# A four-layer decoder on one core: first norm in pairs, output norms inside the solve, experts in blocks of 64 rows

### What is the reference?

```python
def _L0_attn_ref(...):          # x is layer-normed; H, DK, DV = 6, 32, 64
    q = causal_dwconv_silu(x @ Wq.T, conv_wq)   # k, v alike; q and k to unit length
    ...
    _, o = jax.lax.scan(step, S0, ...)          # the delta rule; the kernel solves it for all 64 tokens at once
    var = jnp.mean(jnp.square(o.astype(jnp.float32)), axis=-1, keepdims=True)
    o = o * jax.lax.rsqrt(var + NORM_EPS).astype(o.dtype) * norm_w
    o = o * jax.nn.silu(gate)
    return o.reshape(B, T, H * DV) @ Wo.T

def _L2_ffn_ref(x, weight, scale, expert_masks, router_w):   # 32 experts, each row goes to one
    probs = jax.nn.softmax(jnp.einsum('bsd,ed->bse', x, router_w), axis=-1)
    top1_w, top1_idx = jnp.max(probs, axis=-1), jnp.argmax(probs, axis=-1)
    w_scaled = jnp.clip(jnp.round(weight / THRESH), -1.0, 1.0) * scale[:, None]
    ...
        y = jnp.einsum('bsi,oi->bso', x, w_scaled * mask_e)
        out = jnp.where((top1_idx == e_idx)[..., None], y * top1_w[..., None], out)
```

### Which lines change?

There are three parts. In the first, the block of constants and the block of the first layer norm become one: the rows are loaded by four DMAs of two tiles each and normalised pair by pair with the helpers that later stages use, and the loads of the first sublayer are issued inside this block; those of the second are issued after it.

```diff
-def constants(k):
+def beginning(k, scratch, load):
...
-            sp.dma_start(k.x, k.dram["x"].rearrange("b t d -> (b t) d").rearrange("(j p) d -> p j d", p=P)).then_inc(s["x_in"], 16)
-            sp.dma_start(causal, k.dram["const_causal"]).then_inc(s["causal_in"], 16)
...
+            for i in range(NT // 2):
+                sp.dma_start(k.x[:, 2 * i:2 * i + 2, :], rows[:, 2 * i:2 * i + 2, :]).then_inc(s[f"x{i}"], 16)
+            sp.dma_start(scratch, k.dram["const_causal"]).then_inc(s["causal_in"], 16)
+            sp.dma_start(k.rev, k.dram["const_rev"]).then_inc(s["rev_in"], 16)
+            load()
+            sp.wait_ge(s["rev_in"], 16)
...
+            for i in range(NT // 2):
+                dve.wait_ge(s[f"x{i}"], 16)
+                norm_front(k, s, dve, i)
+                if i:
+                    norm_back(k, s, dve, i - 1)
+            norm_back(k, s, dve, NT // 2 - 1)
...
-        start_loads(0)
+        beginning(k, wreg[1][:, W_COLS[1] - NT * SEQ:], lambda: start_loads(0))
...
-                if n == 0:
-                    layernorm(k)
```

```diff
+            def turn_outputs(c):
+                pe.wait_ge(s["og"], 2 * c + 2)
+                if c:
+                    pe.wait_ge(s["ocopied"], 2 * c)
+                for half in range(2):
+                    for j in range(4 * half, 4 * half + 4):
+                        last = nc.tensor.transpose(ps[:, 6 + half, (j % 4) * P:(j % 4 + 1) * P], o_tm[:, j, c * P:(c + 1) * P], k.ident)
+                    last.then_inc(s["oturned"], 1)
...
+                    if not more and l == 3:
+                        turn_outputs(0)
                 if more:
                     turn(m)
+                else:
+                    turn_outputs(1)
...
+                for h in (a, b):
+                    act.wait_ge(s["Os"], h + 1)
+                    nc.scalar.activation(Um[h % 2], o_tm[:, :, h * DV0:(h + 1) * DV0], ACT.Square).then_inc(s["sq"], 1)
...
+                    if pair == 1 and l == 2:
+                        squares(0)
+                        squares(1)
+                    if pair == 1 and l == 3:
+                        means(0)
+                    if pair == 1 and l == 5:
+                        inverses(0)
+                    if pair == 2 and l == 1:
+                        scaled(0)
+                    if pair == 2 and l == 2:
+                        gated(0)
+                        squares(2)
+                        squares(3)
+                        means(1)
+                    if pair == 2 and l == 3:
+                        inverses(1)
+                        scaled(1)
+                    if pair == 2 and l == 4:
+                        gated(1)
+            squares(4)
+            squares(5)
+            means(2)
+            inverses(2)
```

```diff
-BLOCKS = (TOK - 32) // P + 32
+ROWS = 64
+TILES = (TOK + 31 * ROWS + P - 1) // P
+BLOCKS = TILES * P // ROWS
...
-    GROUP, LOADS, STORES, TURNED, WEIGHTS = 3, 4, 3, 3, 4
+    GROUP, LOADS, STORES, TURNED, WEIGHTS = 2, 4, 3, 3, 6
...
-                pe.wait_ge(s["masked"], b + 1)
+                pe.wait_ge(s["masked"], 2 * b + 2)
...
                 for c in range(KC):
-                    last = nc.tensor.matmul(ps[:, 4 + b % 4, 0:D], sortedT[:, b % TURNED, c, :], weight[:, b % WEIGHTS, c, :],
-                                            start=c == 0, stop=c == KC - 1)
+                    for half in range(2):
+                        own = slice(ROWS * half, ROWS * half + ROWS)
+                        last = nc.tensor.matmul(ps[own, 4 + b % 4, 0:D], sortedT[:, b % TURNED, c, own],
+                                                weight[:, (2 * b + half) % WEIGHTS, c, :],
+                                                start=c == 0, stop=c == KC - 1, tile_position=(0, ROWS * half))
...
                 if b >= WEIGHTS:
-                    dve.wait_ge(s["y"], b - WEIGHTS + 1)
+                    dve.wait_ge(s["y"], (b - WEIGHTS) // 2 + 1)
```

More of the change, by code:

```diff
@@ L106, in bc @@
     return bass.AP(tensor=ap.tensor, offset=ap.offset, ap=lst)
-def constants(k):
+def beginning(k, scratch, load):
     nc = k.nc
-    causal = k.h.rearrange("p j d -> p (j d)")[:, 0:NT * SEQ]
-    with k.stage("zeroed", "ident", "x_in", "causal_in", "halves") as (block, s):
+    arrived = [f"x{i}" for i in range(NT // 2)]
+    with k.stage("zeroed", "ident", "causal_in", "rev_in", "halves", *arrived, *NORM_SEMS) as (block, s):
         @block.sync
         def _(sp):
-            sp.dma_start(k.x, k.dram["x"].rearrange("b t d -> (b t) d").rearrange("(j p) d -> p j d", p=P)).then_inc(s["x_in"], 16)
-            sp.dma_start(causal, k.dram["const_causal"]).then_inc(s["causal_in"], 16)
-            sp.dma_start(k.rev, k.dram["const_rev"]).then_inc(s["x_in"], 16)
-            sp.wait_ge(s["x_in"], 32)
+            rows = k.dram["x"].rearrange("b t d -> (b t) d").rearrange("(j p) d -> p j d", p=P)
+            for i in range(NT // 2):
[4 more added lines that the diff above has]
+            sp.wait_ge(s["rev_in"], 16)
         @block.vector
@@ L125, in _ @@
             nc.vector.memset(k.eps, EPS_LN).then_inc(s["halves"], 1)
+            for i in range(NT // 2):
[4 more added lines that the diff above has]
+            norm_back(k, s, dve, NT // 2 - 1)
             dve.wait_ge(s["causal_in"], 16)
-            nc.vector.tensor_copy(k.causal, causal).then_inc(s["halves"], 1)
+            nc.vector.tensor_copy(k.causal, scratch).then_inc(s["halves"], 1)
             dve.wait_ge(s["ident"], 1)
             nc.vector.tensor_copy(k.ident16, k.ident).then_inc(s["halves"], 1)
+        @block.scalar
+        def _(act):
+            act.wait_ge(s["halves"], 1)
+            norm_scalar_part(k, s, act, (0, 1))
+        @block.tensor
+        def _(pe):
+            pe.wait_ge(s["ident"], 1)
+            for i in range(NT // 2):
+                norm_turn(k, s, pe, i, (0, 1))
         @block.gpsimd
@@ L136, in _ @@
                                     pattern=[[-1, P]], channel_multiplier=1).then_inc(s["ident"], 1)
[L141 to L178, removed]
 NORM_SEMS = ("n_stats", "n_aggr", "n_std", "n_rstd", "n_shift", "n_normed", "n_turned", "n_hT")
@@ L1859, in stage_L2_ffn @@
     MAGIC = 1.5 * 2 ** 23
-    GROUP, LOADS, STORES, TURNED, WEIGHTS = 3, 4, 3, 3, 4
-    groups = BLOCKS // GROUP
-    assert groups * GROUP == BLOCKS
+    GROUP, LOADS, STORES, TURNED, WEIGHTS = 2, 4, 3, 3, 6
+    groups = TILES // GROUP
+    assert groups * GROUP == TILES
     k.work.clear()
@@ L1868, in stage_L2_ffn @@
     before, every = r.take(P, dt=BF16), r.take(P, dt=BF16)
-    step, number = r.take(NT), r.take(BLOCKS)
-    above, place = r.take(E, NT), r.take(NT, E)
+    number = r.take(BLOCKS)
+    place = r.take(NT, E)
     count, nblk, ends, base, one = (r.take(E) for _ in range(5))
@@ L1947, in _ @@
             turn(1)
-            for b in range(BLOCKS):
-                if b + 2 < BLOCKS:
+            for b in range(TILES):
+                if b + 2 < TILES:
                     turn(b + 2)
@@ L2027, in _ @@
             chain.n += 1
-            chain.step(nc.vector.tensor_scalar(step, k.rev[:, 0:NT], -float(P), 32.0 * P, ALU.mult, ALU.add))
             for at in range(0, BLOCKS, 32):
@@ L2043, in _ @@
             chain.step(nc.vector.tensor_reduce(count, ps[:, 5, 0:NT * E].rearrange("p (j e) -> p e j", e=E), AX.X, ALU.add))
-            chain.step(nc.vector.tensor_tensor(above, bc(count, 2, NT), bc(step, 1, E), ALU.is_gt))
-            chain.step(nc.vector.tensor_reduce(nblk, above, AX.X, ALU.add))
+            chain.step(nc.vector.tensor_scalar(count, count, ROWS / 2 - 0.5, 1.0 / ROWS, ALU.add, ALU.mult))
+            chain.step(nc.vector.tensor_scalar(count, count, MAGIC, None, ALU.add))
+            chain.step(nc.vector.tensor_scalar(nblk, count, MAGIC, None, ALU.subtract))
             chain.step(nc.vector.tensor_tensor_scan(ends, one, nblk, 0.0, ALU.mult, ALU.add))
             chain.step(nc.vector.tensor_tensor(base, ends, nblk, ALU.subtract))
-            chain.step(nc.vector.scalar_tensor_tensor(place, bc(base, 1, NT), float(P), ps[:, 6, 0:NT * E].rearrange("p (j e) -> p j e", e=E),
+            chain.step(nc.vector.scalar_tensor_tensor(place, bc(base, 1, NT), float(ROWS), ps[:, 6, 0:NT * E].rearrange("p (j e) -> p j e", e=E),
                                                       ALU.mult, ALU.add))
@@ L2228, in _ @@
             sp.wait_ge(s["blank"], 1)
-            sp.dma_start(k.sorted_in.rearrange("(b p) d -> p b d", p=P), bc(blank, 1, BLOCKS)).then_inc(s["cleared"], 16)
+            sp.dma_start(k.sorted_in.rearrange("(b p) d -> p b d", p=P), bc(blank, 1, TILES)).then_inc(s["cleared"], 16)
             sp.wait_ge(s["cleared"], 16)
@@ L2581, in stage_L0_attn @@
     eye = r.take(SEQ)
+    ss, std = k.spare.take(NT, NH0), k.spare.take(NT, NH0)
+    oT = k.spare.take(NT, 3, P)
     flat = lambda t: t.rearrange("p a b -> p (a b)")
@@ L2773, in copy_w, with roots, copy_outputs @@
```

(125 more changed lines are left out.)

3 lines of the change are left out of this document (2 added, 1 removed).

### What does the profiler show before the change?

How to read it: one execution, slowest core, us unless ns; L and a number is a source line. 1 busy time by engine, 2 the same in 40 slices (tenths; PEclk the granted TensorE clock), 3 DMA queues, 4 the chain that set the end, 5 groups by cost and what they waited for, 6 DMA issues and landing times. The chain is left out here.

```text
span 1583.5 us, 28039 instructions
## 1 busy us (share of the span) xinstructions
PE 1375.3 (87%) x11751; PEld 1041.5 (66%) x11751; DVE 790.3 (50%) x1478; ACT 528.9 (33%) x971; POOL 310.7 (20%) x255
## 2 busy tenths in 40 slices
PE   4778996989999998799987989999779669979988
PEld 2347895557885667688856767888667444657555
DVE  4844445453246471433335655887334537752452
ACT  1331224353225463321131331122424423551451
POOL 0133420201102000111100013333002109831100
PEclk9869998798999999899996989999789879989889
DMA  3000000309005000100047070000036400000000
GB/s 102 1 1 4 4 4 3 106 1 200 3 1 180 1 2 1 31 0 1 1 121 209 2 224 1 1 1 1 1 119 207 142 20 1 1 1 27 1 1 27
DMA packets 80780, 69.41 MB, mean 44 GB/s; under 512 B 21000, under 2 KB 78672, under 8 KB 80528
## 3 DMA queue, kind: packets, MB, share of 16 engines
q1 hardware_dynamic: 79888, 65.53, 14.2%
q0 software_dynamic: 768, 2.10, 0.4%
HBM read 55.29 MB, written 12.32 MB: 43 GB/s over the span
## 5 line engine op out<-in xcount | busy, mean ns | idle before, releaser
L1701 PE MATMUL ps<-rounded 128*128 128x512 f32 x384 | 94.4, 402 | 5.8 <-DVE work L1811 5.3
L1157 PE MATMUL ps<-fixed,work 128*128 128x256 f32 x384 | 91.0, 387 | 4.5 <-DVE weights L1183 2.4
L1416 POOL TENSOR_TENSOR work<-weights,work 32x512 f32<-32x512 f32 x64 | 85.6, 1338 | 23.2 <-ACT work L1395 19.6
L1701 PEld LDWEIGHTS ps<-rounded 128*128 128x128 f32 x384 | 72.6, 191 | 25.2 <-issue 6.3
L1206 POOL TENSOR_TENSOR fixed<-fixed,weights 128x768 f32<-128x768 f32 x32 | 57.9, 1809 | 129.0 <-DVE weights L1187 129.0
L1157 PEld LDWEIGHTS ps<-fixed,work 128*128 128x128 f32 x384 | 70.3, 190 | 18.0 <-DVE weights L1183 6.9
L1729 POOL TENSOR_TENSOR rounded<-weights,rounded 128x256 fp32r<-128x256 f32 x32 | 23.5, 756 | 271.4 <-ACT rounded L1735 271.4
L656 ACT COPY weights<-ps 64x512 f32<-64x512 f32 x96 | 55.6, 579 | 26.2 <-PE ps L615 24.5
L637 PE MATMUL ps<-work,weights 128*128 128x256 f32 x256 | 59.7, 395 | 5.0 <-ACT weights L656 5.0
L233 PE MATMUL ps<-fixed 128*128 128x128 f32 x144 | 31.1, 346 | 35.8 <-ACT fixed L221 17.4
L637 PEld LDWEIGHTS ps<-work,weights 128*128 128x128 f32 x256 | 50.4, 199 | 12.7 <-ACT weights L656 5.4
(11 more groups left out here) (444 smaller groups left out, 3124.6 us busy)
## 6 DMA issues: line engine op xcount, KB each, us to landing
weights<-in_L_ffn_masksT SPq DMA_DIRECT2D x32, 256.0 KB, 6.4
sorted_in<-work SPq DMA_DIRECT2D x1, 4992.0 KB, 16.7
work<-sorted_in SPq DMA_DIRECT2D x13, 384.0 KB, 3.9
sorted_out<-work SPq DMA_DIRECT2D x13, 384.0 KB, 2.7
weights<-in_L_ffn_fc_w SPq DMA_DIRECT2D x16, 256.0 KB
weights<-in_L_xattn_Wq SPq DMA_DIRECT2D x2, 2048.0 KB, 10.1
weights<-in_L_xattn_WoT SPq DMA_DIRECT2D x2, 2048.0 KB, 10.0
weights<-in_L_ffn_Wg SPq DMA_DIRECT2D x8, 256.0 KB, 6.2
```

Of the source, the lines that this page charges most:

```text
L1157: last = nc.tensor.matmul(seen[:, a, :], qf[:, c, u, a, :], k.hT[:, c, part * D:(part + 1) * D], start=c == 0, stop=c == KC - 1)
L1416: last = nc.gpsimd.tensor_tensor(qb[64 + 32 * half:96 + 32 * half, 2 * (u % 2) + e, tok], cs[made, v % 2, :], sn[made, v % 2, :], ALU.add)
L1701: last = nc.tensor.matmul(ps[:, 2 * (n % 2) + i, :], a[:, q % 2, i, c, :], b[:, c, half * BANK:(half + 1) * BANK], start=c == 0 and part = ...
```

### What were the times without the change?

| | us |
|---|---|
| median of 3 runs | 1572.54 |
| profiled execution | 1586.03 |
| its span | 1583.5 |
| first layer norm, its last copy starts | 16.01 |
| last block of the first attention, from its square to the start of the next stage | 242.5 to 273.7 |
| expert products, first and last start | 1207.3 to 1248.9 |
| TensorE busy | 1375.3 (87%) |
| VectorE busy | 790.3 (50%) |
| ScalarE busy | 528.9 (33%) |
| GpSimd busy | 310.7 (20%) |

### What did the forecast say?

The prediction took the kernel as a chain of stages, bounded by when three changed stretches hand over; 9.5 + 7.5 + 10 = 27 us less takes 1572.5 to 1546 us, with a range of 1537 to 1556.

### Faster or slower?

The edit saved 1.5% of the run time.

The changed kernel took 1555.11 us (median of 4 runs, 1551.98 to 1560.24) against 1572.55 us before (median of 4, 1569.97 to 1573.07). Run against run the ratio is 0.9848, with a 95% interval of 0.9806 to 0.9889: 24 us less, with 17 to 31 us inside the interval; the two medians, 17.4 us apart, lie at its lower end. The profiled execution took 1560.24 us, its span 1558.3 us, at a mean granted clock of 0.920; the one profiled before took 1586.03 us at 0.912, so what separates these two profiles is in part the clock and not the change.

What follows compares the result with a forecast made beforehand.

Steps and rivals of the forecast that it cites:

- the sum of 27 us: Whole kernel: 9.5 us at the start, 7.5 at the output norms and 10 at the experts, together 27 us less.
- Start: a barrier held by SyncE's issues: First projection waits at 23.73 us for a barrier behind SyncE's load issues; expected at about 14 us, 9.5 us less.
- Output norms: 12.5 us given back, 5 charged, 7.5 net: First sublayer: last output copy to next stage falls from 31.5 to 19 us; work inserted in the solve costs 5.
- Experts: 10 us, from 48 weights at 0.73 us: Expert loop: VectorE's 48 masked weights take 35 us from 1203.4 us, so the end comes about 10 us earlier.
- A tile of two halves would need 1.1 us of TensorE: Expert loop: two 64-column products side by side cost as much as one full one, 1.1 us for each of 24 tiles.
- That the parts' gains would add to the time of a run: Whole kernel: the gains of the three changed stretches sum, 9.5 + 7.5 + 10 = 27 us, from 1572.5 to 1546 us.
- The rival that the inserted work would lengthen the solve by 19 us: Solve: every inserted operation falls on its chain, about 19 us against 12.5; part of a slower case, about 1583 us, chance 0.02.

Runs made afterwards that it cites:

- run 15: Not a label but part of "run 15 times": the kernel before, unchanged, in 15 runs on another chip; 1580.14 us.

### Why was the prediction right, and where it was not?

The main cause of the measured outcome is that three handovers which bounded their stages come earlier. With each part alone the kernel took 1565.9 us (start), 1569.2 us (output norms) and 1572.9 us (experts), against 1580.1 us of the kernel before on the same chip: 14, 11 and 7 us, each with an interval of its ratio below 1. These contain the clock that each execution was granted (last point of the list). Read from the stretches they act in, the parts give about 8, 7 to 8 and 6 to 7 us, about 22 together, inside the 17 to 31 us that the ratio of the whole change allows. The predicted 1546 us was 9 us below the median of 1555.1. The mechanisms and the order of size held, and the sum of 27 us was too high: the median came in 0.9 us inside the slow end of the stated range (1556), one of the four runs (1560.24) outside it, and runs of one kernel differ by more than that with their granted clock, so it is in part luck that the range held.

- *Start: a barrier held by SyncE's issues, 9.5 us.* The mechanism is shown: moving the norm's block ahead of the second sublayer's load issues, and nothing else, brought the projection from 23.7 to 17.5 us, and the stage behind the first attention from 273.7 to 265.0 us (264.0 with the whole first part). The size was off by 1.5 us: the projection started at 15.6 us, not 14. The mis-sized term is the price of an issue: the 20 issues up to the last weights took 12.15 us, 0.61 each, and not 0.5.
- *Output norms: 12.5 us given back, 5 charged, 7.5 net.* The net was right, both terms were too large, so it is partly luck that they cancelled. Behind the solve 10.4 us were gained (from 32.1 to 21.7 us with this part alone). The four pairs took 10.7 us, as put (2.6 each), but ahead of and behind them it was 11.0 us, 9.6 from the last copy to the first addition and 1.4 at the end, where the prediction put 8; the first product of two tiles took 3.8 us there at a granted clock of 0.66, the second 2.75 at 1.00. In the solve about 2.8 us were lost, nearly all in the third pair of heads (2.7 us), and 2.0 of them are two groups of eight transposes at 1.0 us each; the sums and gates fell mostly into VectorE's idle time.
- *Experts: 10 us, from 48 weights at 0.73 us.* This term missed most, in size. The stretch from first product to first addition gained 6.2 to 6.4 us. The 48 weights took 38.6 us and not 35, which is the 3.6 us that are missing, since the row of four behind the 0.73 us shows none of the gaps of 0.3 us that come every three to eight of them.
- *A tile of two halves would need 1.1 us of TensorE.* This step was wrong, though it cost little here, as VectorE came last in any case. With half of the masked weights left out the tiles still came every 1.38 us; with two tiles turned and then two multiplied, every 1.23. Each switch from full-width transposes to half-width products and back costs 0.30 us, 0.15 at each handover; in the kernel before, with full-width products at the same clock, a block came every 1.09 us. The products' own price (8 instructions in 1.08 us) was read rightly, but from a place with few switches. The Trainium skill, "TensorEngine Tiling (Array Packing)", section "Key Properties", says that changing the tiling mode, not just the tile, drains TensorE. By that rule a switch has a price of its own, and these two runs agree.
- *That the parts' gains would add to the time of a run.* In the stretches they do (about 22 us from the parts alone; in the whole change 21.0 us up to the experts' first addition, of the start's part about 4 lost, mostly to the clock, and 1.4 gained by it in the solve). In the times of runs the three add to 32 us, more than the whole change gained. The kernel before, run 15 times on one chip, had spans from 1572.8 us at a mean granted clock of 0.922 to 1584.7 us at 0.910. A straight line through those 15 runs, about 0.7 us for 0.001 of clock, taken at each run's own clock, leaves 9.2, 6.8 and 6.9 us for the three parts alone. That is a correction by a fitted line and not a measurement, but it agrees with what the stretches show. In the profile of the whole change the 32 narrow products of the first attention took 6.0 us, mostly at the low level of 1.2 GHz, in another execution 5.9 us, and in three more with a start 6 to 9 us earlier than before 3.7 to 4.4 us.

The rival that the inserted work would lengthen the solve by 19 us was far off: the third pair of heads grew by 2.7 us, and the first two hardly.

### What carries over to other kernels?

Look for engines that reach a barrier late because they issue transfers for a later stage: moving one block ahead of such issues was worth 6 us at its handover here. Work pulled into a tight loop costs where it stands on the loop's busiest engine (here TensorE's transposes) and next to nothing where it fills idle time (squares, sums, gates). When a change halves the width of products to use the array's halves side by side, count the switches to full-width work and group them, and price a long row of small instructions from a long stretch, not from four in a row.

### What did the runs show of the hardware that was not expected?

- A change between full-width float32 transposes and products in two column halves, to and fro, costs 0.30 us (two tiles in 2.46 instead of 2.77 us), seen as idle time of the weight load, 0.38 us ahead of the transposes and 0.17 us ahead of the products, with "issue" as its releaser. Between full-width transposes and full-width products the kernel before shows 0.15 us less at each handover.
- The granted clock can be at 1.2 GHz in a stretch in one execution and at 2.4 GHz in the next, with the same work before it. In the changed kernel the clock was 0.50 from 56 to 60 us; in a kernel that differs from it only after 1180 us it was 1.00 until the products ended at 58.2 us, and they took 3.74 us instead of 6.01. The Trainium skill, "TensorE: Matmul & The Clock Gate", section "Part 1: The HAM clock gate", calls the number of matmuls at the low level at a kernel's start run-variable; these runs show such a difference in the middle of a stage.
- VectorE's row of register-addressed products shows gaps of about 0.3 us that no wait explains, 0.80 us instead of 0.73 each over 48. In the changed kernel there are nine with "issue" as releaser, of 0.16 to 0.42 us, 2.8 us in all. What makes them was not tried.
